# Two adjacency GNN stages on one core: GpSimd enters the last stage's steps at once, the last unit's scaling is spread over them, and two small pieces of work change place

## The edit

In the last stage GpSimd no longer scales, shifts and completes the last unit ahead of its steps: the root stands in step 0, the scaling in step 2, the shift in step 3, the input's addition in step 4 and the root of the following normalisation in step 5. VectorE's moments of that group move from step 1 to step 4. For this the first six steps of all engines are written out (two before) and the loop runs over the rest. The attention columns on VectorE move from ahead of unit 46's second part to a place between its first and second residual. ScalarE's first normalisation of the last stage moves from the middle of the last unit's GELUs to ahead of them.

```diff
--- before.py
+++ after.py
@@ -230,13 +230,13 @@
 
         block = ctx.enter_context(nc.Block())
 
-        def final_steps(eng, step):
-
-            step(0, 0)
-            step(1, 1)
-            with eng.Fori(0, GROUPS // 2 - 3) as i:
-                step(2 * i + 2, 0)
-                step(2 * i + 3, 1)
+        def final_steps(eng, step, peeled=2):
+
+            for k in range(peeled):
+                step(k, k % 2)
+            with eng.Fori(peeled // 2, GROUPS // 2 - 2) as i:
+                step(2 * i, 0)
+                step(2 * i + 1, 1)
             for k in range(GROUPS - 4, GROUPS):
                 step(k, k % 2)
 
@@ -506,11 +506,14 @@
                 if relu_norm is not None:
                     relu_root(relu_norm)
                 scale_rows(l, t)
+                shift_rows(l, t)
 
             def scale_rows(l, t):
                 wait_alone(pool, norm2_done, t + 1)
                 nc.gpsimd.tensor_tensor(unit_state(t), unit_state(t), row(l, "gamma2"), ALU.mult
                                         ).then_inc(gamma2_done, 1)
+
+            def shift_rows(l, t):
                 wait_alone(pool, gamma2_done, t + 1)
                 nc.gpsimd.tensor_tensor(unit_state(t), unit_state(t), row(l, "beta2"), ALU.add
                                         ).then_inc(x_ready, 1)
@@ -593,12 +596,21 @@
 
             def final_step(k, p):
 
+                at = k if isinstance(k, int) else None
                 wait_alone(pool, kept_done, k + 1)
-                if not (isinstance(k, int) and k == 0):
+                if at == 0:
+                    root(norm2_index(UNITS - 1))
+                if at == 2:
+                    scale_rows(last, UNITS - 1)
+                if at == 3:
+                    shift_rows(last, UNITS - 1)
+                if at == 4:
+                    add_input(GROUPS - 1)
+                if at != 0:
                     add_result(k - 1)
-                if not (isinstance(k, int) and k + 3 >= GROUPS):
+                if at is None or at + 3 < GROUPS:
                     final_mask(k + 3, 1 - p, 1 - p, (k + 3) // 2 + 2 if p else (k + 2) // 2)
-                if isinstance(k, int) and k == 1:
+                if at == 5:
                     relu_root(2 * GROUPS - 1)
 
             gather_scale(last, UNITS - 1)
@@ -608,14 +620,13 @@
             relu_root(2 * GROUPS - 4)
             final_mask(0, 0, 0, 1)
             scale_rows(last, UNITS - 2)
+            shift_rows(last, UNITS - 2)
             add_input(GROUPS - 2)
             final_mask(1, 1, 0, 2)
             relu_root(2 * GROUPS - 3)
             relu_root(2 * GROUPS - 2)
             final_mask(2, 0, 0, 3)
-            feed_scale(last, UNITS - 1)
-            add_input(GROUPS - 1)
-            final_steps(pool, final_step)
+            final_steps(pool, final_step, 6)
             add_result(GROUPS - 1)
 
 
@@ -820,9 +831,8 @@
             act.wait_ge(wo_loaded, 2 * DMA)
             act.wait_ge(agg_done, UNITS)
             nc.scalar.activation(wo_hi, wo_raw, ACT.Copy).then_inc(wo_hi_done, 1)
+            final_norm(0)
             for f in range(FB):
-                if f == 4:
-                    final_norm(0)
                 gelu(last, UNITS - 1, f)
             h_hi(0, UNITS)
             final_norm(1)
@@ -1265,6 +1275,20 @@
                 wait_alone(dve, x1_done, d + 1)
                 relu_moments(GROUPS + d, lambda c: tile_state(d, c))
 
+            def attention_columns():
+                dve.wait_ge(wo_loaded, 2 * DMA)
+                for i in range(2 * KB):
+                    part, k = i // KB, i % KB
+                    ins = nc.vector.scalar_tensor_tensor(
+                        products[:, k, part, :], wo_raw[:, k, :], 1.0, vec[:, 0, part, :],
+                        ALU.mult, ALU.mult, accum_out=wa[:, i:i + 1])
+                ins.then_inc(wa_done, 1)
+                dve.wait_ge(wa_done, 1)
+                nc.vector.tensor_copy(wa_hi[:, :], wa).then_inc(wa_hi_done, 1)
+                dve.wait_ge(wa_hi_done, 1)
+                nc.vector.tensor_tensor(wa_lo[:, :], wa, wa_hi[:, :].bitcast(F32), ALU.subtract
+                                        ).then_inc(wa_split, 1)
+
             def begin(t, gathers=True):
                 feed_low(t, 0)
                 if gathers:
@@ -1274,7 +1298,7 @@
                 feed_low(t, 2)
 
             def complete(t, gathers=True, l_after=None, l_weights=None, attend_0=False,
-                         enters=False, final=None):
+                         enters=False, final=None, targets=False):
                 feed_low(t, 3)
                 if gathers:
                     residual1(t + 1)
@@ -1310,6 +1334,8 @@
                     enter(t + AHEAD)
                 if final is not None:
                     final_moments(final)
+                if targets:
+                    attention_columns()
                 residual2(t, 1)
                 norm2_moments(t)
 
@@ -1375,19 +1401,7 @@
                 complete(t0 + g, l_after=last, final=g - 2)
                 begin(t0 + g + 1)
                 norm2(t0 + g)
-            dve.wait_ge(wo_loaded, 2 * DMA)
-            for i in range(2 * KB):
-                part, k = i // KB, i % KB
-                ins = nc.vector.scalar_tensor_tensor(
-                    products[:, k, part, :], wo_raw[:, k, :], 1.0, vec[:, 0, part, :],
-                    ALU.mult, ALU.mult, accum_out=wa[:, i:i + 1])
-            ins.then_inc(wa_done, 1)
-            dve.wait_ge(wa_done, 1)
-            nc.vector.tensor_copy(wa_hi[:, :], wa).then_inc(wa_hi_done, 1)
-            dve.wait_ge(wa_hi_done, 1)
-            nc.vector.tensor_tensor(wa_lo[:, :], wa, wa_hi[:, :].bitcast(F32), ALU.subtract
-                                    ).then_inc(wa_split, 1)
-            complete(UNITS - 2, final=GROUPS - 4)
+            complete(UNITS - 2, final=GROUPS - 4, targets=True)
             begin(UNITS - 1, gathers=False)
 
 
@@ -1479,10 +1493,10 @@
                     project_low(k + 1, 1 - p)
                 if isinstance(k, int) and k == 0:
                     norm2(UNITS - 1)
-                if isinstance(k, int) and k == 1:
+                if isinstance(k, int) and k == 4:
                     final_moments(GROUPS - 1)
 
-            final_steps(dve, final_step)
+            final_steps(dve, final_step, 6)
 
 
 def kernel(**inputs):
```

## The computation

```python
def _L0_gnn_ref(...):                       # 3 layers
    for l in range(3):
        scores = si[:, :, None] + sj[:, None, :] + attn_b[l]
        attn = softmax(where(mask, leaky(scores), -inf))
        h = layernorm(x + attn @ x, g1[l], beta1[l])
        ff = gelu(h @ W1[l] + b1[l]) @ W2[l] + b2[l]
        x = layernorm(h + ff, g2[l], beta2[l])

def _L1_gnn_ref(h, adj, W, a):
    Wh = h @ W
    e = (Wh @ a1)[:, :, None] + (Wh @ a2)[:, None, :]
    e = where(adj > 0, leaky(e), NEG_INF)
    attention = softmax(e)
    kth = top_k(attention, 16)[..., -1:]
    attention = where(attention < kth, 0.0, attention)
    return elu(attention @ Wh)

h = maximum(layernorm(x), 0.0)
x = x + L0(h, adj)
h = maximum(layernorm(x), 0.0)
x = x + L1(h, adj, W, a)
```

## Baseline

| | |
|---|---|
| time, median of 3 runs | 1637.31 us (1636.22 to 1639.19) |
| profiled execution, its own time | 1633.52 us |
| its span in the profile | 1631.7 us |
| TensorE matmul busy | 1565.8 us, 96% |
| VectorE / ScalarE / GpSimd busy | 1359.3 / 1239.0 / 888.2 us |
| share of TensorE in the chain that ended last | 90% |
| mean granted TensorE clock | 0.984 |

### Profiler output for the unedited kernel

How to read it: one execution, slowest core, us unless ns; L and a number is a source line. 1 busy time by engine, 2 the same in 40 slices (tenths; PEclk the granted TensorE clock), 3 DMA queues, 4 the chain that set the end, 5 groups by cost and what they waited for, 6 DMA issues and landing times.

```text
span 1631.7 us, 35558 instructions
## 1 busy us (share of the span) xinstructions
PE 1565.8 (96%) x10752; PEld 1452.0 (89%) x10752; DVE 1359.3 (83%) x4011; ACT 1239.0 (76%) x2410; POOL 888.2 (54%) x728
## 2 busy tenths in 40 slices
PE   3699999999999999999999999999999999999995
PEld 3599999999999999999999999999999998989995
DVE  6699999999888787878787878888888886888884
ACT  2688888888877777777777777777777775689995
POOL 2355555656554545454554555666666666365553
PEclk9799999999999999999999999999999999999997
DMA  5210101010101000000000020010101011122221
GB/s 171 101 64 32 64 32 64 32 64 6 46 7 40 7 13 6 8 12 6 13 6 13 33 72 19 20 39 19 39 19 39 19 33 44 35 78 77 77 65 52
DMA packets 54507, 64.78 MB, mean 40 GB/s; under 512 B 2624, under 2 KB 47168, under 8 KB 54336
## 3 DMA queue, kind: packets, MB, share of 16 engines
q1 hardware_dynamic: 54464, 64.25, 12.1%
HBM read 51.66 MB, written 12.58 MB: 39 GB/s over the span
## 4 chain that ended last, share of the span: by engine, by line
PE 90%; DVE 5%; ACT 2%; issue 1%; POOL 1%; DMA 0%; POOLq 0%; SPq 0%; DVEq 0%; ACTq 0%
PE y_ps L844 12%; PE y_ps L846 12%; PE y_ps L845 12%; PE z_ps L844 11%; PE z_ps L845 11%; PE z_ps L846 11%; PE s_ps L844 4%; PE s_ps L846 4%; PE s_ps L845 4%; PE z_ps L888 3%; PE s_ps L867 3%; PE s_ps L856 1%; DVE w_lo L1254 1%; PE z_ps L867 1%; DVE pt_lo L1189 0%
## 5 line engine op out<-in xcount | busy, mean ns | idle before, releaser
L844 PE MATMUL y_ps<-w_hi,gt_hi 128*128 128x256 f32 x1536 | 440.0, 286 | 0.6 <-DVE gt_lo L1224 0.6
L845 PE MATMUL y_ps<-w_lo,gt_hi 128*128 128x256 f32 x1536 | 435.6, 284 | 0.0
L846 PE MATMUL y_ps<-w_hi,gt_lo 128*128 128x256 f32 x1536 | 435.6, 284 | 0.0
L687 ACT ACTIVATE z_ps<-z_ps,b_col 128x512 f32<-128x512 f32 x384 | 254.2, 662 | 156.8 <-PE z_ps L846 142.3
L844 PE MATMUL z_ps<-ht_hi,w_hi 128*128 128x512 f32 x768 | 304.8, 397 | 12.5 <-DVE ht_lo L1218 10.6
L1224 DVE TENSOR_TENSOR gt_lo<-z_ps,gt_hi 128x512 fp32r<-128x512 f32 x384 | 262.3, 683 | 55.0 <-ACT gt_hi L690 54.2
L845 PE MATMUL z_ps<-ht_lo,w_hi 128*128 128x512 f32 x768 | 300.7, 391 | 0.0
L846 PE MATMUL z_ps<-ht_hi,w_lo 128*128 128x512 f32 x768 | 299.7, 390 | 0.0
L844 PEld LDWEIGHTS y_ps<-w_hi,gt_hi 128*128 128x128 f32 x1536 | 295.4, 192 | 3.1 <-DVE gt_lo L1224 1.2
L845 PEld LDWEIGHTS y_ps<-w_lo,gt_hi 128*128 128x128 f32 x1536 | 295.7, 193 | 1.9
L846 PEld LDWEIGHTS y_ps<-w_hi,gt_lo 128*128 128x128 f32 x1536 | 295.5, 192 | 0.0
(11 more groups left out here) (150 smaller groups left out, 3695.1 us busy)
## 6 DMA issues: line engine op xcount, KB each, us to landing
h_bias<-in_adj SPq DMA_DIRECT2D x19, 512.0 KB, 4.4
state<-in_x SPq DMA_DIRECT2D x16, 512.0 KB, 3.6
mask<-mask_store SPq DMA_DIRECT2D x32, 256.0 KB, 2.8
w_raw<-in_x SPq DMA_DIRECT2D x16, 512.0 KB, 3.5
out_x<-state SPq DMA_DIRECT2D x16, 512.0 KB, 3.1
w_raw<-in_adj SPq DMA_DIRECT2D x13, 512.0 KB, 4.5
w_raw<-in_w SPq DMA_DIRECT2D x12, 512.0 KB, 4.3
mask_store<-mask SPq DMA_DIRECT2D x16, 256.0 KB, 4.3
```

The costliest lines, as they stand in the source:

```text
L687: nc.scalar.activation(z_ps[:, f % RING, :], z_ps[:, f % RING, :], ACT.Gelu, bias=b1_col[:, bass.ds(l * FB + f, 1)]).then_inc(g_done, 1)
L844: nc.tensor.matmul(out_ap, l_hi, r_hi, start=(first and n == 0), stop=False)
L845: nc.tensor.matmul(out_ap, l_hi, r_lo, start=False, stop=False)
L846: ins = nc.tensor.matmul(out_ap, l_lo, r_hi, start=False, stop=(last and n == len(pairs) - 1))
```

## Forecast, written ahead of the run

TensorE was taken to bound the kernel nearly everywhere, its idle and slow-clock time near the end being winnable. Gains of 10 us less 4 given back made 6 us net: 1631.3 us, range 1626.8 to 1635.0.

## Measured

The edit saved 0.76% of the run time.

The changed kernel takes 1624.92 us (median of 4 runs, 1623.88 to 1628.28) against 1638.25 us for the kernel before (4 runs, 1636.22 to 1639.20); the ratio is 0.9924 (95% interval 0.9905 to 0.9942), so it is faster by 0.6 to 0.95%. The forecast was 1631.3, with 1626.8 to 1635.0.

What follows compares the result with a forecast made beforehand.

Steps and rivals of the forecast that it cites:

- the give-back: Last unit's normalisation on VectorE: two of four parts may wait for GpSimd's result additions; 2.5 us plus 1.5 for clock.
- the columns' move: Attention columns on VectorE, to before the second residual: TensorE's 1.82 us idle and 1.74 us slow clock go, about 3.5.
- the prediction's way to no gain: Both moved VectorE pieces wait for GpSimd's adds throughout, TensorE idles and slows: about 1637 us; within 0.2% given 0.17.
- ScalarE's earlier normalisation: Last stage, normalisation on ScalarE made earlier: wins perhaps 0.5 us.
- GpSimd's order: Last stage: fourth mask some 15 us earlier, removing TensorE's idle and slow-clock time and small waits, about 6 us.
- The gross sum: Columns, GpSimd's new order and ScalarE's normalisation together, before anything is given back: 10 us.
- TensorE's wait of 3.46 us for that mask: Last stage: TensorE idle 3.46 us of 18.80 for GpSimd's late fourth mask, with 1.69 more for the clock.

## Looking back

### Why the prediction was wrong: the give-back of 4 us was 0.3

**What made the gain.** The main cause is GpSimd's new order in the last stage: run alone it made the stretch from the last unit's aggregation to the fourth step 6.2 us shorter and the kernel 0.32% faster (ratio 0.9968, interval 0.9950 to 0.9986). The two small moves alone (the attention columns to a later place on VectorE, ScalarE's normalisation to ahead of the GELUs) made that stretch 5.4 us shorter (ratio 0.9972). All together it went from 116.07 to 104.80 us.

**The direction and the gains were right.** The prediction put the columns' move at 3.5 us; it measured 3.93. It took TensorE's 1.82 us of idle time and added the time lost at the slower clock behind it, and both went: the window that followed had a clock of 0.88 before and 1.00 after. What made the columns dear in their old place is in the rows: two of the four met additions of GpSimd and took 2.60 us each, and 0.42 us without one. In the new place one of them does and takes 1.51 us, and TensorE does not wait. So the prediction's way to no gain, in which the columns wait for GpSimd's additions there too, came about for one of the four and cost TensorE nothing.

```profile
1343.50 0.42 DVE L1381 SCALAR_TENSOR_TENSOR g_raw<-vec 128x256 bf16<-128x256 f32 x1
1343.85 2.60 DVE L1381 SCALAR_TENSOR_TENSOR g_raw<-vec 128x256 bf16<-128x256 f32 x1
1346.38 2.60 DVE L1381 SCALAR_TENSOR_TENSOR g_raw<-vec 128x256 bf16<-128x256 f32 x1
...
1361.97 1.51 DVE L1282 SCALAR_TENSOR_TENSOR g_raw<-vec 128x256 bf16<-128x256 f32 x1
```

```profile
1343.52 2.65 POOL L512 TENSOR_TENSOR state<-state,vec 128x1024 f32 x1 [1.91 <-DVE state L1076]
1346.32 2.38 POOL L515 TENSOR_TENSOR state<-state,vec 128x1024 f32 x1 [0.15 <-POOL state L512]
...
1360.80 2.40 POOL L561 TENSOR_TENSOR state<-state,w_raw 128x1024 f32<-128x1024 f32 x1
```

In each group the last row is the changed kernel and the others are the kernel before. ScalarE's earlier normalisation was put at 0.5 us and measured 1.12; its 2.07 us had stood between two GELUs, and TensorE's 0.56 us wait for the last low part is gone. GpSimd's order was put at 6 us before the give-back and measured 6.65 (6.32 net and 0.33 given back). The gross sum, 10 us, measured 11.7.

**The step that failed is the give-back.** The prediction said that VectorE's normalisation of the last unit would meet GpSimd's two result additions, that two of its four parts would wait, and that TensorE would lose 4 us, idle time and slower clock together. They did meet. But the additions began 0.84 us after the normalisation, and its parts start 0.32 us apart, so three parts were off before the first addition started at 1416.02; the fourth alone waited, and took 2.47 us. That made VectorE 2.06 us late (3.44 against 1.38). In the kernel before, VectorE stood idle for 0.75 us behind the normalisation, and TensorE needed the next low part about 1 us later than it came. These took up the lateness but for 0.17 us of TensorE's waiting, and the granted clock stayed at 1.00. The give-back was 0.33 us. Without that term the prediction's own sum is 10 us and the time 1627.3. The measured gain is 7.3 us above the forecast one (13.3 against 6): 3.7 us are the give-back, 1.7 us the three gains, which were put too small, and about 2 us stand between the medians and the traces (see below).

**The mechanism behind that term was real.** With 1 us of unused work put ahead of the normalisation two parts waited, VectorE's four parts took 6.30 us, TensorE idled 4.02 us, the clock fell to 0.87 over 13.5 us, and the stretch grew by 5.3 us. About 1 us of that idle time is the added work itself; without it some 3 us would be left (an estimate, 4.02 less 0.98), near the 2.5 us that the prediction let reach TensorE. The prediction priced a case that the kernel misses by some 0.2 us: the third part starts about 0.6 us after the first, so an addition that came by then would have caught two. Its rows put the end of ScalarE's exponential 0.7 us after the normalisation's start, which was already too late to catch two; it did not lay the four starts beside it, and the additions came at 0.84. The Trainium skill's page "SBUF — State Buffer", section "SBUF: two separate sides", says that GpSimd and certain instructions of VectorE (in a two-port mode, or with two inputs from SBUF, the on-chip memory) share a pair of ports by an exclusive lock, which the one that starts first holds for its whole instruction. The traces agree for the additions (parts of 0.41 us take 2.4 to 2.6 when they meet one); they differ for GpSimd's mask operation of 2.8 us, during which, in the run with the unused work, the third part took about 1.1 us and the fourth 0.40.

**Why the fourth mask was not the whole of GpSimd's gain.** The prediction read TensorE's wait of 3.46 us for that mask as the loss. With the mask made early and only the scaling left ahead of the steps, 2.35 of the 5.9 us that the new order is worth came back. The rest lay behind the mask, unseen as a wait of TensorE: VectorE's negation (1.81 us against 0.17) and its keeping of the weights (3.96 against 1.67) waited for GpSimd's additions, and TensorE then idled 1.82 us for the kept weights and 0.88 us for a low part. The profile names only the releaser that comes last. How the remainder splits between VectorE's waits and ScalarE, which also waited for GpSimd's additions (2.76 us with the early mask) before it could overwrite their operand, no run separates.

**The rest of the distance.** The traces show 11.4 us from the change; the medians differ by 13.3, with an interval of about 9.5 to 15.6 us. The difference lies within what the executions of one kernel vary by, as the last section shows.

### What to carry to other kernels

When a late engine feeds several consumers, the wait that the profile names is only the last to end: look at what else the late work holds, and expect to win the full sum only by moving the work itself. Where two engines' instructions exclude each other, the cost of a new meeting is a matter of which instructions are already under way: lay both on one time line at the granularity of single parts, compare the lateness with the consumer's slack, and give the case on either side of the edge its own price. Here 1 us more work ahead was the difference between 0.2 and 4.0 us of idle TensorE, 1 us of it the work itself.

### What the runs showed of the hardware that was not expected

At the end of a layer TensorE does 32 matmuls of one column (the bias terms). While they ran or about 1 us behind them the granted clock fell to half in some executions and not in others, with the same instructions: in the changed kernel they ran from 489.86 to 494.54 and the clock fell at 492.2. That they are the cause no run shows. Windows over the end of the first layer, the kernel before and then the changed one:

```profile
485.50:500.00 14.50, 14.50 (x122) 14.31 (x121) 12.37 (x40) 10.76 (x19) 2.74 (x5) 1.00 0.25 79
```

```profile
486.00:503.50 17.50, 17.50 (x122) 17.31 (x121) 12.29 (x40) 10.67 (x19) 2.67 (x5) 0.80 0.21 64
```

The same 122 matmul records took 14.5 us at a clock of 1.00 and 17.5 at 0.80; the changed kernel lost 3.1 us here and won 1.5 at the end of the second layer, where the kernel before was at 0.88. Its window and the changed kernel's:

```profile
930.10:944.50 14.40, 14.40 (x109) 14.24 (x108) 11.04 (x32) 9.95 (x18) 3.02 (x5) 0.88 0.23 74
```

```profile
933.50:946.50 13.00, 13.00 (x110) 12.80 (x109) 11.05 (x32) 10.00 (x17) 3.16 (x6) 1.00 0.23 73
```

Twenty runs of the kernel before lie around 1634, 1636.5 and 1639.4 us, some 3 us apart, about what the larger of these two falls cost, and their mean granted clocks go down with them (0.984 to 0.985, 0.981 to 0.984, 0.980 to 0.981). How many falls each of them had is not on record; the profiled execution of the kernel before, 1633.5 us, is of the quickest group and already had the one of 1.5 us.

An idle time of 1.82 us was followed by a slower clock in one place (the columns, 0.88 over the next window) and by none in another (the kept weights in the kernel with the early mask, 1.00):

```profile
1434.00:1445.00 11.00, 9.49 (x73) 8.82 (x73) 10.43 (x27) 8.99 (x15) 8.02 (x8) 1.00 0.24 73
```
